# A Mamba and mixture-of-experts layer on one core: the order of the prologue, and one product with C for both halves of a step

## The chip, the core and the metric

One core of a Trainium2 chip runs the whole kernel. The metric is device microseconds, the median of several executions.

## What is computed

For 2 batches of 512 tokens, width 256, fp32 (cut to what matters):

```python
x  = L0_attn_x;  xn = layernorm(x)
# selective scan, state 16
x_dbl = xn @ W_xproj.T                    # 64 for delta, 16 for B, 16 for C
delta = softplus(x_dbl[..., :64] @ W_dt.T + b_dt)
dA = exp(delta[..., None] * -exp(A_log)); bx = delta[..., None] * B * xn[..., None]
h  = dA * h + bx;  y = (h * C).sum(state) # over the 512 tokens, one after the other
# experts: 8 of width 176, the best 2 by softmax; one shared of width 704
ffn = sum_e gate_e * (silu(xn @ Wg) * (xn @ Wu)) @ Wd  +  sigmoid(xn @ Wsg) * shared(xn)
out = x + y + D * xn + ffn
```

## The kernel before

Each engine has its program written out by hand, and semaphores tie them; an engine works strictly in the order of its program. Two kinds of work run interleaved.

**Chunks.** The 704 + 8 x 176 hidden units, with padding, are cut into 17 groups m of 128, and a chunk k is one group for one batch, 34 in all; `FFN` lists their order. TensorE does `up(k)` and `gated(k)`, six matmuls each (fp32 split into a high and a low part, so three products for each half of the width). ScalarE's `tanh(k)`, VectorE's `weigh_up(k)` (up times the routing gates) and `silu(k)`, GpSimd's `hidden(k)` (their product) follow, then TensorE's `down(k)`. The first `RAW` = 2 chunks have no gates yet: ScalarE's `raw_up` copies them out of PSUM and GpSimd's `weigh` multiplies later. Weights of group m lie in one of `WS` buffers: SyncE's `load_w`, ScalarE's `high_w` (rounding to the high part), GpSimd's `low_w` (the rest).

**Steps.** A step s is one of the 16 states of one batch, 32 in all, over both halves kc of the width (128 channels each) and all 512 tokens. ScalarE's `decay(s, kc)` writes the exponential into PSUM bank DA + kc; GpSimd's `drive(s)` makes bx from u and a broadcast row of B; VectorE's `scan(s, kc)` runs the recurrence in PSUM, `weigh_h(s, kc)` multiplies with the broadcast row of C; TensorE's `turn_y(s)` transposes the result and adds it into the output's banks. SyncE's `load_b` and `load_c` bring the rows, three buffers each, back from DRAM, where `save_rows(b)` has put them.

The main loop runs on every engine over k = 2 to 33 with s = k - 2 (TensorE: from 3; it does y(s), then down(k - 1), behind the projections of k).

**Prologue.** For each batch: layernorm (VectorE `measure`, `moments`, `roots`; ScalarE `root`), `normalise`, transposes `turn_x`, copies `turned_x`, `high_x`, `low_x`, then `project_x` and `copy_proj`, the router (`turn_small`, `logits`, `router_exp`, `route`, GpSimd's `replicate`, TensorE's `turn_gates`, ScalarE's `gates`), and softplus (`full_rank`, `soft_abs`, `soft_exp`, `soft_log`, `make_delta`, `make_u`). Batch 0's comes first; batch 1's is woven into the first chunks and the first iterations of the loop, at places that the `if k == ...` lines say. ScalarE's log is in another table set than tanh, so a table load comes before and after it. GpSimd normalises batch 1. `save_rows(1)` stands in SyncE's queue ahead of all rows from step 3 on.

Of the kernel before, what the change touches and what calls it, by code (L numbers as in the profile page):

```python
# [65 lines left out]
def build(nc, x, w, wproj, wdt, alog, dskip, consts, out):  # L66
    ctx = ExitStack()
    with ctx:
# [79 lines left out]
        xn_pool = sem("xn_pool")  # L148
# [45 lines left out]
        PROJ = (DA, ACC)  # L194
# [20 lines left out]
        @block.sync  # L215
        def _(sp):
            xv = x.rearrange("(t p) d -> p t d", p=P)
            ov = out.rearrange("(t p) d -> p t d", p=P)

            def load_w(m):  # L220
                if m >= WS:
                    sp.wait_ge(wl_ready, m - WS + 1)
                    sp.wait_ge(down_done, last_k(m - WS) + 1)
                sp.dma_start(w_r[:, m % WS, :], w[m]).then_inc(w_in[m % WS], 16)

            def save_rows(b):
                sp.wait_ge(proj_ready, b + 1)
                sp.dma_start(rows[b], proj[ROW_B:PR, b, :]).then_inc(rows_out[b], 16)

            def load_b(s):  # L230
                if s % N == 0:
                    sp.wait_ge(rows_out[s // N], 16)
                if s >= 3:
                    sp.wait_ge(bx_ready, KC * (s - 2))
                sp.dma_start(bb[:, s % 3, :], rows[s // N, s % N][None, :].to_broadcast([P, L]))\
                  .then_inc(b_in[s % 3], 16)

            def load_c(s):
                if s >= 3:
                    sp.wait_ge(hc_ready, KC * (s - 2))  # L240
# [36 lines left out]

        @block.gpsimd
        def _(pool):
# [38 lines left out]
            def normalise(b):  # L318
                pool.wait_ge(nm_ready, b + 1)
                for t in range(TB * b, TB * b + TB):  # L320
                    pool.tensor_scalar(xn[:, t, :], xt[:, t, :], mv[:, t, 0:1], rs[:, t:t + 1],  # L321
                                       ALU.subtract, ALU.mult).then_inc(xn_pool, 1)

# [33 lines left out]
            normalise(1)  # L357
            drive_first()
            replicate(0)
            weigh(0)  # L360
            hidden(0)
            drive(1)
            weigh(1)
            hidden(1)
            low_w(3)
            for k in range(RAW, NF):
# [3 lines left out]
                for m in range(4, CHUNKS):  # L370
# [14 lines left out]
        def _(act):  # L385
# [4 lines left out]
            def normalise():  # L390
                act.wait_ge(nm_ready, 1)
                for t in range(2, TB):
                    act.activation(xn[:, t, :], xt[:, t, :], ACT.Identity, bias=nm[:, t:t + 1], scale=rs[:, t:t + 1])\
                       .then_inc(xn_act, 1)
# [37 lines left out]
            def decay(s, kc):  # L432
# [6 lines left out]
                else:  # L439
                    act.wait_ge(hc_ready, KC * (s - 1) + kc + 1)  # L440
# [15 lines left out]
            normalise()  # L456
# [6 lines left out]
            act.activation(A[:, :], A[:, :], ACT.Exp).then_inc(A_exp, 1)  # L463
            high_w(1)
# [8 lines left out]
            tanh(0)  # L473
            decay(0, 1)
            turned_x(1)
            raw_up(1)
            high_x(1)
            tanh(1)
            gates(0)
            high_w(3)  # L480
            for k in range(RAW, NF):
                s = k - LEAD
                if s + 1 < S:
                    decay(s + 1, 0)
                for m in range(4, CHUNKS):
# [17 lines left out]
        def _(dve):  # L503
# [20 lines left out]
            def roots(b):  # L524
# [5 lines left out]
                link(dve.tensor_scalar(rt[:, t], rt[:, t], -0.5, 1.5, ALU.mult, ALU.add))  # L530
                link(dve.tensor_tensor(rs[:, t], rs[:, t], rt[:, t], ALU.mult))
# [31 lines left out]
            def logits(b):  # L563
                t = tiles(b)
                dve.wait_ge(sm_ps, b + 1)
                small = ps[:, PROJ[b], :].rearrange("p (t c) -> p t c", t=TB)[:, :, ROW_G:ROW_B]
                dve.tensor_copy(sm[:, t, :], small).then_inc(sm_copied, 1)
                dve.wait_ge(sm_copied, b + 1)
                link(dve.tensor_reduce(rmx[:, t], sm[:, t, 0:E], AX.X, ALU.max))
                dve.tensor_tensor(lg[:, t, 0:E], sm[:, t, 0:E], rmx[:, t, None].to_broadcast([P, TB, E]), ALU.subtract)  # L570
                dve.tensor_scalar(lg[:, t, E], sm[:, t, E], -1.0, 80.0, ALU.mult, ALU.min).then_inc(lg_ready, 1)

            def route(b):
# [11 lines left out]
                link(dve.tensor_tensor(ties[:, :, :, :], other, own, ALU.is_equal))  # L585
                link(dve.tensor_tensor(ties[:, :, :, :], ties[:, :, :, :],
# [12 lines left out]
            def weigh_h(s, kc):  # L599
                dve.wait_ge(scanned, KC * s + kc + 1)  # L600
                if kc == 0:
                    dve.wait_ge(c_in[s % 3], 16 * (s // 3 + 1))
                    if s >= 2:
                        dve.wait_ge(y_done, s - 1)
                dve.tensor_tensor(hc[:, s % 2, kc, :], ps[:, DA + kc, :], cc[:, s % 3, :], ALU.mult)\  # L605
                   .then_inc(hc_ready, 1)
# [39 lines left out]
            dve.wait_ge(A_exp, 1)  # L646
            dve.tensor_scalar(A[:, :], A[:, :], -1.0, None, ALU.mult).then_inc(A_ready, 1)
# [4 lines left out]
            route(0)  # L652
            silu(0)
            turned_x(1)
            for k in range(RAW, NF):
                s = k - LEAD
                scan(s, 0)
                weigh_h(s, 0)
                if k == 2:
                    silu(1)  # L660
                    copy_proj(1)
                scan(s, 1)
                weigh_h(s, 1)
                if k == 2:
                    logits(1)
                    for kc in range(KC):
                        low_x(1, kc)
                if k == 3:
                    route(1)
                weigh_up(k)  # L670
                silu(k)
                if k == 3:
                    for kc in range(KC):
                        make_delta(1, kc)
                if k in (6, 7):
                    make_u(1, k - 6)
# [4 lines left out]
        def _(pe):  # L681
            def turn_x(b):
                for j in range(TB):
                    if b:
                        pe.wait_ge(xn_pool, j + 1)
# [9 lines left out]
            def project_x(b):  # L695
                if b:
                    pe.wait_ge(delta_ready, KC)
# [6 lines left out]
            def full_rank(b, kc):  # L704
                pe.wait_ge(proj_ready, b + 1)
                if b:
                    pe.wait_ge(xl_ready, KC * (b + 1))
# [10 lines left out]
            def turn_gates(b):  # L718
                pe.wait_ge(delta_ready, KC * (b + 1))
                if b == 0:  # L720
                    pe.wait_ge(sm_copied, NB)
# [42 lines left out]
            def turn_y(s):  # L764
                b = s // N
                for kc in range(KC):
                    pe.wait_ge(hc_ready, KC * s + kc + 1)
# [34 lines left out]
            turn_y(0)  # L802
            down(1)
            for k in range(RAW + 1, NF):
# [3 lines left out]
                if k == RAW + 2:  # L808
# [58 lines left out]
```

## Time and profile before

| | |
|---|---|
| median of 3 executions | 223.91 us (223.67 to 224.48) |
| profiled execution | 224.14 us, of which 221.9 us are the profile's span |
| busy share of the span | TensorE 92%, VectorE 86%, GpSimd 74%, ScalarE 41% |
| granted TensorE clock, mean | 0.985 |
| on the chain that ended last | TensorE 71%, VectorE 14%, GpSimd 4%, DMA 3% |

A share of busy time is a mean over a prologue, in which the engines wait for one another, and a steady part. The chain of waits says which of them the end hangs on, stage by stage. A VectorE operation that waits for an access shows as a long one, not as idle time.

### The profile page before, as it was taken

The numbers are of one execution on the slowest core, as the hardware profiler recorded it, in microseconds if no ns is written. First come the engines' busy times: TensorE is split into PE (matmuls) and PEld (weight loads), VectorE is DVE, ScalarE is ACT, GpSimd is POOL, SyncE is SP. The second block draws the span as 40 slices with busy tenths as digits, with TensorE's granted clock in tenths as the row PEclk, the third lists the DMA queues.
The fourth block names the chain that finished last, engine by engine and source line by source line (L and its number), as shares of the span: only waits on it lengthen the run. The fifth ranks groups of instructions, "written<-read, shape, count | busy, mean of one in ns | idle before, by whom it ended". The sixth has DMA issues, their size and how long they took to land.

```text
span 221.9 us, 3068 instructions
## 1 busy us (share of the span) xinstructions
PE 203.6 (92%) x1014; PEld 164.9 (74%) x1014; DVE 191.3 (86%) x277; ACT 91.5 (41%) x149; POOL 164.9 (74%) x116
## 2 busy tenths in 40 slices
PE   7695869698799899999999999999999999999992
PEld 3243546587688688888888888888888888888871
DVE  2899845899997999999999998999999999999963
ACT  2698317921533353443434343434343434343310
POOL 4249805968667799999999999998896969696520
PEclk9998599999999999999999999999999999999999
DMA  6919003120215447171725344544526164310005
GB/s 199 337 58 251 0 11 95 50 73 22 95 51 173 123 164 252 24 240 49 211 73 190 107 153 109 154 122 139 172 93 192 68 192 133 113 62 3 0 0 189
DMA packets 14589, 26.31 MB, mean 119 GB/s; under 512 B 1645, under 2 KB 4142, under 8 KB 14574
## 3 DMA queue, kind: packets, MB, share of 16 engines
q1 hardware_dynamic: 14302, 25.86, 38.0%
q10 hardware_dynamic: 272, 0.26, 0.3%
q8 instruction: 8, 0.13, 0.3%
q14 instruction: 7, 0.06, 0.1%
HBM read 24.93 MB, written 1.18 MB: 118 GB/s over the span
## 4 chain that ended last, share of the span: by engine, by line
PE 71%; DVE 14%; issue 5%; POOL 4%; DMA 3%; ACT 1%; POOLq 1%; DVEq 0%; SPq 0%
PE ps L732 35%; PE ps L760 22%; PE ps L769 11%; DVE ps L596 4%; PE ps L700 2%; POOL xn L321 2%; DMA xt<-x 1%; DMA w_r<-w 1%; POOL bx L309 1%; DVE hc L605 1%; DVE gate L579 1%; PE ps L691 1%; DVE stats L514 1%; DVE proj L551 1%; DVE rt L530 1%
## 5 line engine op out<-in xcount | busy, mean ns | idle before, releaser
L596 DVE TENSOR_TENSOR_SCAN ps<-ps,bx 128x512 f32<-128x512 f32 x64 | 78.3, 1223 | 1.0 <-POOL bx L309 1.0
L309 POOL TENSOR_TENSOR bx<-u,bb 128x1024 f32<-128x1024 f32 x31 | 74.4, 2400 | 0.0
L441 ACT ACTIVATE ps<-delta,A 128x512 f32<-128x512 f32 x64 | 44.1, 689 | 65.4 <-DVE hc L605 65.4
L760 PE MATMUL ps<-w_r,hid 128*128 128x256 f32 x272 | 64.6, 380 | 2.4 <-POOL hid L339 2.4
L339 POOL TENSOR_TENSOR hid<-ag,qs 128x512 f32<-128x512 f32 x34 | 44.1, 1296 | 27.5 <-DVE ag L620 27.2
L732 PE MATMUL ps<-xh,wg_h 128*128 128x512 f32 x136 | 60.5, 445 | 0.6 <-DVE qs L613 0.6
L760 PEld LDWEIGHTS ps<-w_r,hid 128*128 128x128 f32 x272 | 49.0, 190 | 9.1 <-issue 3.8
L732 PE MATMUL ps<-xh,wg_l 128*128 128x512 f32 x136 | 53.8, 396 | 0.0
L732 PE MATMUL ps<-xl,wg_h 128*128 128x512 f32 x136 | 53.5, 393 | 0.0
L605 DVE TENSOR_TENSOR hc<-ps,cc 128x512 f32<-128x512 f32 x64 | 44.2, 691 | 2.2
L452 ACT ACTIVATE th<-ps 128x512 f32<-128x512 f32 x34 | 20.3, 597 | 40.1 <-PE ps L732 40.1
L769 PE MATMUL ps<-con,hc 128*128 128x128 f32 x256 | 33.7, 273 | 2.0 <-DVE hc L605 2.0
L620 DVE SCALAR_TENSOR_TENSOR ag<-th,ps 128x512 f32<-128x512 f32 x34 | 23.3, 686 | 13.5 <-ACT th L452 13.5
L769 PEld LDWEIGHTS ps<-con,hc 128*128 128x128 f32 x256 | 29.8, 140 | 6.6 <-DVE hc L605 2.6
L732 PEld LDWEIGHTS ps<-xh,wg_h 128*128 128x128 f32 x136 | 25.9, 190 | 6.4 <-issue 1.5
L732 PEld LDWEIGHTS ps<-xh,wg_l 128*128 128x128 f32 x136 | 25.8, 190 | 5.8
L732 PEld LDWEIGHTS ps<-xl,wg_h 128*128 128x128 f32 x136 | 25.9, 191 | 5.5 <-issue 0.5
L283 POOL TENSOR_TENSOR wg_l<-w_r,wg_h 128x512 fp32r<-128x512 f32 x17 | 21.8, 1282 | 10.8 <-ACT wg_h L409 10.8
L613 DVE TENSOR_TENSOR qs<-ps,cb 128x512 f32<-128x512 f32 x32 | 21.8, 681 | 2.6 <-POOL hid L339 2.6
L409 ACT ACTIVATE wg_h<-w_r 128x512 fp32r<-128x512 f32 x17 | 10.4, 618 | 1.7 <-DMA w_r<-w 1.7
L328 POOL TENSOR_TENSOR qs<-qs,cb 128x512 f32<-128x512 f32 x2 | 2.6, 1279 | 8.8 <-ACT cb L430 8.8
L691 PE MATMUL ps<-con,xn 128*128 128x128 f32 x16 | 3.4, 330 | 5.0 <-POOL xn L321 3.1
(72 smaller groups left out, 110.6 us busy)
## 6 DMA issues: line engine op xcount, KB each, us to landing
bb<-rows SPq DMA_DIRECT2D x32, 256.0 KB, 3.9
cc<-rows SPq DMA_DIRECT2D x32, 256.0 KB, 3.7
w_r<-w SPq DMA_DIRECT2D x17, 384.0 KB, 3.1
out<-xt SPq DMA_DIRECT2D x4, 256.0 KB, 2.2
xt<-x SPq DMA_DIRECT2D x1, 512.0 KB, 5.5
xt<-x ACTq DMA_DIRECT2D x1, 256.0 KB, 3.6
xt<-x SPq DMA_DIRECT2D x1, 256.0 KB, 3.3
dsk<-dskip SPq DMA_DIRECT2D x1, 128.0 KB, 6.6
```

The source lines that it names most:

```text
L283: pool.tensor_tensor(wg_l[:, s, :], w_r[:, s, 0:2 * KC * P], wg_h[:, s, :].bitcast(F32), ALU.subtract)\
L309: pool.tensor_tensor(bx[:, s % 2, :, :], u[:, :, tokens(b)], bs[:, None, :].to_broadcast([P, KC, L]), ALU.mult).then_inc(bx_ready, KC)
L339: pool.tensor_tensor(hid[:, k % 2, :], ag[:, k % 2, :], qs[:, k % 2, :], ALU.mult).then_inc(hid_ready, 1)
L441: act.activation(ps[:, DA + kc, :], delta[:, kc, tokens(b)], ACT.Exp, scale=A[:, kc * N + n:kc * N + n + 1]).then_inc(dA_ready, 1)
L452: act.activation(th[:, k % 2, :], ps[:, G, :], ACT.Tanh, scale=0.5).then_inc(th_ready, 1)
L596: dve.tensor_tensor_scan(ps[:, DA + kc, :], ps[:, DA + kc, :], bx[:, s % 2, kc, :], 0.0, ALU.mult, ALU.add).then_inc(scanned, 1)
L605: dve.tensor_tensor(hc[:, s % 2, kc, :], ps[:, DA + kc, :], cc[:, s % 3, :], ALU.mult)\
L613: dve.tensor_tensor(qs[:, k % 2, :], ps[:, U, :], cb[:, pattern(m), b, :], ALU.mult)\
L620: dve.scalar_tensor_tensor(ag[:, k % 2, :], th[:, k % 2, :], 1.0, ps[:, G, :], ALU.add, ALU.mult)\
L732: last = pe.matmul(ps[:, bank, :], gate_up(wt, m, which, kc), xs[:, kc, tokens(b)], start=kc == 0 and k == 0, stop=kc == KC - 1 and k == 2)
L760: last = pe.matmul(acc(b)[:, j, :], hid[:, k % 2, j * P:(j + 1) * P], w_r[:, m % WS, 2 * KC * P:], start=first and j % 2 == 0, stop=True, ...
L769: last = pe.matmul(acc(b)[:, j, kc * P:(kc + 1) * P], hc[:, s % 2, kc, j * P:(j + 1) * P], ident, is_transpose=True, start=False, stop=Tru ...
```

## The change

- Chunks: `WS` goes from 4 to 6, so six groups of batch 0 come first, then six of batch 1.
- Step: VectorE scans both halves, then does one product with C over 2 x 512 elements; `decay` of both halves waits for it, and both stand behind `tanh(k)`.
- Batch 1's layernorm products move from GpSimd to ScalarE. Its transposes, copies and projections move to iterations 2 to 4, its router and softplus to 4 to 6, `make_u` to 8 and 9.
- `silu(1)` and two `low_w` move ahead of the loop. `route` is cut into `compare` and `choose` with `silu` between them for batch 0. Some small VectorE operations are replaced. A's sign is turned on ScalarE. Batch 1's projection goes to another PSUM bank.

```diff
-WS = 4
+WS = 6
-FFN = [(m, b) for b in range(NB) for m in range(4)] + [(m, b) for m in range(4, CHUNKS) for b in range(NB)]
+FFN = [(m, b) for b in range(NB) for m in range(WS)] + [(m, b) for m in range(WS, CHUNKS) for b in range(NB)]
-        PROJ = (DA, ACC)
+        PROJ = (DA, ACC + 3)
@@ GpSimd
-            normalise(1)
             drive_first()
             replicate(0)
-            weigh(0)
-            hidden(0)
             drive(1)
-            weigh(1)
-            hidden(1)
-            low_w(3)
+            for k in range(RAW):
+                weigh(k)
+                hidden(k)
+                low_w(3 + k)
...
-                if k == 3:
+                if k == 6:
                     replicate(1)
@@ ScalarE
             act.activation(A[:, :], A[:, :], ACT.Exp).then_inc(A_exp, 1)
+            act.wait_ge(A_exp, 1)
+            act.activation(A[:, :], A[:, :], ACT.Copy, scale=-1.0).then_inc(A_ready, 1)
...
             tanh(0)
+            raw_up(1)
             decay(0, 1)
-            turned_x(1)
-            raw_up(1)
-            high_x(1)
+            normalise(TB, TB + 2)
             tanh(1)
+            normalise(TB + 2, NT)
+            high_w(3)
+            high_w(4)
             gates(0)
-            high_w(3)
             for k in range(RAW, NF):
                 s = k - LEAD
-                if s + 1 < S:
-                    decay(s + 1, 0)
...
                 tanh(k)
-                if k == 4:
+                if k == 2:
+                    turned_x(1)
+                    high_x(1)
+                if k == 6:
                     gates(1)
                 if s + 1 < S:
-                    decay(s + 1, 1)
-                if k == 2:
+                    for kc in range(KC):
+                        decay(s + 1, kc)
+                if k == 4:
                     router_exp(1)
                     for kc in range(KC):
                         soft_abs(1, kc)
@@ VectorE, roots and compare
-                link(dve.tensor_scalar(rt[:, t], rt[:, t], -0.5, 1.5, ALU.mult, ALU.add))
-                link(dve.tensor_tensor(rs[:, t], rs[:, t], rt[:, t], ALU.mult))
+                link(dve.scalar_tensor_tensor(rt[:, t], rt[:, t], -0.5, rs[:, t], ALU.mult, ALU.mult))
+                link(dve.scalar_tensor_tensor(rs[:, t], rs[:, t], 1.5, rt[:, t], ALU.mult, ALU.add))
...
-                link(dve.tensor_scalar(rsum[:, t, 1], eg[:, t, E], 1.0, None, ALU.add))
-                link(dve.reciprocal(rsum[:, t, :], rsum[:, t, :]))
-                dve.tensor_copy(gate[:, t, 0], rsum[:, t, 1])
+                link(dve.scalar_tensor_tensor(rsum[:, t, 1], eg[:, t, E], 1.0, eg[:, t, E], ALU.add, ALU.max))
+                link(dve.reciprocal(rsum[:, t, 0], rsum[:, t, 0]))
+                dve.reciprocal(gate[:, t, 0], rsum[:, t, 1])
@@ VectorE, order
-            def weigh_h(s, kc):
+            def weigh_h(s):
+                dve.wait_ge(scanned, KC * (s + 1))
...
+                dve.tensor_tensor(hc[:, s % 2, :, :], ps[:, DA:DA + KC, :],
+                                  cc[:, s % 3, None, :].to_broadcast([P, KC, L]), ALU.mult).then_inc(hc_ready, 1)
...
-            route(0)
+            compare(0)
             silu(0)
-            turned_x(1)
+            choose(0)
+            silu(1)
             for k in range(RAW, NF):
                 s = k - LEAD
-                scan(s, 0)
-                weigh_h(s, 0)
-                if k == 2:
-                    silu(1)
-                    copy_proj(1)
-                scan(s, 1)
-                weigh_h(s, 1)
-                if k == 2:
-                    logits(1)
+                for kc in range(KC):
+                    scan(s, kc)
+                weigh_h(s)
+                weigh_up(k)
+                silu(k)
+                if k == 2:
+                    turned_x(1)
+                if k == 3:
                     for kc in range(KC):
                         low_x(1, kc)
-                if k == 3:
-                    route(1)
-                weigh_up(k)
-                silu(k)
-                if k == 3:
+                if k == 4:
+                    copy_proj(1)
+                    logits(1)
+                if k == 5:
+                    compare(1)
+                    choose(1)
                     for kc in range(KC):
                         make_delta(1, kc)
-                if k in (6, 7):
-                    make_u(1, k - 6)
+                if k in (8, 9):
+                    make_u(1, k - 8)
@@ TensorE
             up(0)
             gated(0)
+            up(1)
+            gated(1)
+            up(2)
+            gated(2)
             turn_x(1)
-            up(1)
-            project_x(1)
-            gated(1)
-            turn_small(1)
-            up(2)
             turn_gates(0)
-            gated(2)
-            for kc in range(KC):
-                full_rank(1, kc)
-            down(0)
-            turn_y(0)
-            down(1)
             for k in range(RAW + 1, NF):
                 s = k - LEAD
                 up(k)
                 gated(k)
-                if k == RAW + 2:
+                if k == RAW + 1:
+                    down(0)
+                    down(1)
+                    turn_y(0)
+                if k == 4:
+                    project_x(1)
+                if k == 5:
+                    turn_small(1)
+                    for kc in range(KC):
+                        full_rank(1, kc)
+                if k == 6:
                     turn_gates(1)
                 turn_y(s)
                 down(k - 1)
```

## Rows read from the trace of the kernel before

**Rows 1.** Chain of waits, in order of time: start us, us, what.
```profile
81.88 2.74 PE ps L732 x12
84.61 0.87 PE ps L769 x8
85.49 1.73 PE ps L760 x8
...
204.84 2.75 PE ps L732 x12
```

**Rows 2.** Busy time by window, chunk 9 to chunk 33: columns as its head line.
```profile
core 0: us, PE busy (x) PEld busy (x) DVE busy (x) ACT busy (x) POOL busy (x), PEclk, DMA share, GB/s
...
81.52:209.84 128.32, 128.32 (x675) 110.47 (x673) 118.72 (x145) 51.00 (x83) 110.77 (x68) 1.00 0.41 124
```

**Rows 3.** Timeline, one steady period: start us, us, engine, line, tiles [idle before <-releaser].
```profile
153.96 1.03 PE L769 MATMUL ps<-con,hc 128*128 128x128 f32 x8
154.15 0.60 ACT L452 ACTIVATE th<-ps 128x512 f32<-128x512 f32 x1 [0.88 <-PE ps L732]
154.65 0.69 ACT L441 ACTIVATE ps<-delta,A 128x512 f32<-128x512 f32 x1
154.79 0.69 DVE L620 SCALAR_TENSOR_TENSOR ag<-th,ps 128x512 f32<-128x512 f32 x1 [0.33 <-ACT th L452]
...
155.39 1.22 DVE L596 TENSOR_TENSOR_SCAN ps<-ps,bx 128x512 f32<-128x512 f32 x1
```

**Rows 4.** Groups by line, 13 to 82 us: busy us, mean ns | idle.
```profile
L605 DVE TENSOR_TENSOR hc<-ps,cc 128x512 f32<-128x512 f32 x15 | 10.4, 691 | 0.5
...
L584 DVE TENSOR_TENSOR beats<-pr 128x256 f32<-128x256 f32 x2 | 0.8, 424 | 0.1
```

**Rows 5.** Timeline of ScalarE at chunk 6.
```profile
67.65 0.63 ACT L409 ACTIVATE wg_h<-w_r 128x512 fp32r<-128x512 f32 x1 [1.75 <-DMA w_r<-w]
```

**Rows 6.** DMA issues: KB each, median us to landing.
```profile
bb<-rows SPq DMA_DIRECT2D x32, 256.0 KB, 3.9
```

**Rows 7.** Timeline of VectorE and GpSimd, 13 to 48 us.
```profile
13.74 2.56 POOL L283 TENSOR_TENSOR wg_l<-w_r,wg_h 128x512 fp32r<-128x512 f32 x2 [3.01 <-ACT wg_h L409]
...
13.94 1.13 DVE L529 TENSOR_TENSOR rt<-rt,ve 128x4 f32<-128x4 f32 x1
...
45.70 2.41 POOL L309 TENSOR_TENSOR bx<-u,bb 128x1024 f32<-128x1024 f32 x1
...
46.04 2.09 DVE L579 COPY gate<-rsum 128x4 f32<-128x4 f32 x1
```

**Rows 8.** Timeline of VectorE at chunk 2.
```profile
38.45 0.69 DVE L613 TENSOR_TENSOR qs<-ps,cb 128x512 f32<-128x512 f32 x1 [2.62 <-POOL hid L339]
```

**Rows 9.** Timeline of TensorE: first projection of chunks 3, 4 and 9.
```profile
45.05 0.59 PE L732 MATMUL ps<-xh,wg_h 128*128 128x512 f32 x1
...
51.37 0.47 PE L732 MATMUL ps<-xh,wg_h 128*128 128x512 f32 x1 [0.60 <-DVE qs L613]
...
81.52 0.58 PE L732 MATMUL ps<-xh,wg_h 128*128 128x512 f32 x1
```

**Rows 10.** Timeline of TensorE: project_x(0).
```profile
10.23 1.94 PE L700 MATMUL ps<-xnT,wproj_s 128*106 128x512 f32 x4 [0.30 <-DVE xnT L542]
```

**Rows 11.** Timeline of ScalarE: batch 1's router exponential and softplus.
```profile
38.07 0.23 ACT L425 ACTIVATE eg<-lg 128x36 f32<-128x36 f32 x1
38.20 1.09 ACT L413 ACTIVATE soft<-ps 128x512 f32<-128x512 f32 x2
...
39.15 1.17 ACT L417 ACTIVATE soft<-soft 128x512 f32<-128x512 f32 x2
...
40.34 1.28 ACT L421 ACT_TABLE_LOAD   x1
...
41.63 1.15 ACT L421 ACTIVATE soft<-soft 128x512 f32<-128x512 f32 x2
```

**Rows 12.** Busy time by window: columns as in Rows 2, PEclk the granted clock.
```profile
20.00:21.00 1.00, 0.25 (x2) 0.01 (x1) 0.90 (x7) 0.99 (x2) 1.00 (x1) 1.00 1.03 381
21.00:22.00 1.00, 0.69 (x2) 0.29 (x2) 0.97 (x3) 0.73 (x2) 1.00 (x2) 0.54 0.78 285
...
27.00:28.00 1.00, 1.00 (x2) 0.30 (x1) 0.10 (x1) 0.62 (x1) 0.00 (x0) 0.55 0.00 0
```

More of the change, by code:

```diff
@@ L147, in build @@
         xn_act = sem("xn_act")
-        xn_pool = sem("xn_pool")
         xnT_ps = sem("xnT_ps")
@@ L239, in load_c @@
                 if s >= 3:
-                    sp.wait_ge(hc_ready, KC * (s - 2))
+                    sp.wait_ge(hc_ready, s - 2)
                 sp.dma_start(cc[:, s % 3, :], rows[s // N, N + s % N][None, :].to_broadcast([P, L]))\
@@ L316, in drive_first @@
                     pool.tensor_tensor(bx[:, 0, kc, :], u[half(0, kc)], bb[:, 0, :], ALU.mult).then_inc(bx_ready, 1)
[L318 to L322, printed above, removed]
             def weigh(k):
@@ L369, in _ @@
                     drive(s + 1)
-                for m in range(4, CHUNKS):
+                for m in range(5, CHUNKS):
                     if first_k(m) - 2 == k:
                         low_w(m)
-                if k == 3:
+                if k == 6:
                     replicate(1)
@@ L388, in root, with normalise @@
                 act.activation(sd[:, tiles(b)], ve[:, tiles(b)], ACT.Sqrt).then_inc(sd_ready, 1)
-            def normalise():
-                act.wait_ge(nm_ready, 1)
-                for t in range(2, TB):
+            def normalise(lo, hi):
+                act.wait_ge(nm_ready, lo // TB + 1)
+                for t in range(lo, hi):
                     act.activation(xn[:, t, :], xt[:, t, :], ACT.Identity, bias=nm[:, t:t + 1], scale=rs[:, t:t + 1])\
@@ L439, in decay @@
                 else:
-                    act.wait_ge(hc_ready, KC * (s - 1) + kc + 1)
+                    act.wait_ge(hc_ready, s)
                 act.activation(ps[:, DA + kc, :], delta[:, kc, tokens(b)], ACT.Exp,
@@ L455, in _ @@
             root(0)
-            normalise()
+            normalise(2, TB)
             high_w(0)
@@ L473, in _ @@
             tanh(0)
+            raw_up(1)
             decay(0, 1)
-            turned_x(1)
-            raw_up(1)
-            high_x(1)
+            normalise(TB, TB + 2)
             tanh(1)
+            normalise(TB + 2, NT)
+            high_w(3)
+            high_w(4)
             gates(0)
-            high_w(3)
             for k in range(RAW, NF):
                 s = k - LEAD
-                if s + 1 < S:
-                    decay(s + 1, 0)
-                for m in range(4, CHUNKS):
+                for m in range(5, CHUNKS):
                     if first_k(m) - 2 == k:
@@ L566, in logits @@
                 small = ps[:, PROJ[b], :].rearrange("p (t c) -> p t c", t=TB)[:, :, ROW_G:ROW_B]
+                dve.tensor_scalar(lg[:, t, E], small[:, :, E], -1.0, 80.0, ALU.mult, ALU.min)
                 dve.tensor_copy(sm[:, t, :], small).then_inc(sm_copied, 1)
@@ L569, in logits, with compare @@
                 link(dve.tensor_reduce(rmx[:, t], sm[:, t, 0:E], AX.X, ALU.max))
-                dve.tensor_tensor(lg[:, t, 0:E], sm[:, t, 0:E], rmx[:, t, None].to_broadcast([P, TB, E]), ALU.subtract)
-                dve.tensor_scalar(lg[:, t, E], sm[:, t, E], -1.0, 80.0, ALU.mult, ALU.min).then_inc(lg_ready, 1)
-            def route(b):
+                dve.tensor_tensor(lg[:, t, 0:E], sm[:, t, 0:E], rmx[:, t, None].to_broadcast([P, TB, E]),
+                                  ALU.subtract).then_inc(lg_ready, 1)
+            def compare(b):
                 t = tiles(b)
@@ L585, in route, with choose @@
                 link(dve.tensor_tensor(ties[:, :, :, :], other, own, ALU.is_equal))
+            def choose(b):
+                t = tiles(b)
                 link(dve.tensor_tensor(ties[:, :, :, :], ties[:, :, :, :],
@@ L597, in scan @@
                                        ALU.mult, ALU.add).then_inc(scanned, 1)
-            def weigh_h(s, kc):
[L600 to L606, printed above, removed]
+            def weigh_h(s):
+                dve.wait_ge(scanned, KC * (s + 1))
+                dve.wait_ge(c_in[s % 3], 16 * (s // 3 + 1))
+                if s >= 2:
+                    dve.wait_ge(y_done, s - 1)
+                dve.tensor_tensor(hc[:, s % 2, :, :], ps[:, DA:DA + KC, :],
+                                  cc[:, s % 3, None, :].to_broadcast([P, KC, L]), ALU.mult).then_inc(hc_ready, 1)
             def weigh_up(k):
@@ L645, in _ @@
             roots(1)
-            dve.wait_ge(A_exp, 1)
-            dve.tensor_scalar(A[:, :], A[:, :], -1.0, None, ALU.mult).then_inc(A_ready, 1)
             logits(0)
@@ L684, in turn_x @@
                     if b:
-                        pe.wait_ge(xn_pool, j + 1)
+                        pe.wait_ge(xn_act, j + 3)
                     elif j < 2:
@@ L696, in project_x @@
                 if b:
-                    pe.wait_ge(delta_ready, KC)
+                    pe.wait_ge(xl_ready, KC * NB)
                 for kc in range(KC):
@@ L705, in full_rank @@
                 pe.wait_ge(proj_ready, b + 1)
-                if b:
-                    pe.wait_ge(xl_ready, KC * (b + 1))
+                if b and kc:
+                    pe.wait_ge(sm_copied, NB)
                 pe.matmul(ps[:, Z[b] + kc, :], wdt_s[:, kc, :], proj[0:R + 1, b, :], start=True, stop=True)\
@@ L765, in turn_y @@
                 b = s // N
+                pe.wait_ge(hc_ready, s + 1)
                 for kc in range(KC):
-                    pe.wait_ge(hc_ready, KC * s + kc + 1)
                     for j in range(TB):
```

2 lines of the change are left out of this document (removed).

## The prediction

> **What bounds the kernel now.** I read the chain of waits first. From 81.5 us to chunk 33's projections it is TensorE alone, the same three pieces 24 times [rows 1]: twelve projections 2.75, eight y transposes 0.87, eight down products 1.73, together 5.35 us. The window view agrees: 128.32 us of TensorE in 128.32 [rows 2]. The timeline of one period then shows who follows whom [rows 3]: VectorE idles 0.33 before the silu product, which waits for tanh, which waits for TensorE; the next step's first scan starts 0.60 after that product. So the steady part is TensorE's, with VectorE 0.3 behind it, and the change removes no matmul there. What is open is when chunk 9 starts, at 81.52 before. Had TensorE never waited after chunk 0's start at 14.95, it would be near 67: nine chunks' projections 24.7, eight downs 13.8, seven y transposes 6.1, some 7.7 for batch 1's transposes and small products. The change is worth the shift of chunk 9, plus what the period and the tail do.
>
> **The tail.** The last silu waits for tanh and that for TensorE, as before: 0.
>
> **The period.** The merged product: 128x256 costs 0.424, 128x512 costs 0.691 [rows 4]; the slope gives 0.691 + 2 x 0.267 = 1.23 for 128x1024, for two that take 1.30 by their starts and end. Bounds 1.07 (four times the slope, no overhead) and 1.38 (twice 0.691); I take the slope with the overhead once, as both widths show one. VectorE ends at most 0.15 earlier, TensorE is not touched. Both exponentials now follow tanh: the first would run from 154.65 to 155.34, where the next scan starts at 155.39 already [rows 3]. The cover is 0.05, and behind it the 0.33 of slack. Sum for 24 periods: 0. The Trainium skill (Advanced Engine Details and Errata, The Read-Write Bubble) says that SBUF and PSUM latency shows as a bubble between instructions and asks for tiles of 512 or 1024 elements; the two widths agree. By that rule the merge would pay in each step, which makes a rival below.
>
> **Six weight buffers.** ScalarE's rounding of chunk 4's weights waited 1.75 for its DMA, with tanh queued behind [rows 5]; chunks 7 and 8 start 6.45 apart instead of 5.35, so 1.1 goes. The two more loads at the start stand ahead of batch 0's rows in SyncE's queue. A b row takes 3.9 to land [rows 6]; issued at 14.65, it would be wanted at 19.1, so between 0 and 1 us of delay, hidden or not; I take 0.5 on the first drive.
>
> **Batch 0, to chunk 4.** A's negation moves from VectorE (0.17) to ScalarE (0.25 with its wait), ahead of two weight roundings that have room. GpSimd's four normalisations (5.9 us) go to ScalarE, two ahead of tanh(1), where it waits for TensorE anyway, two behind it, 0.6 each and done before TensorE comes to turn_x(1): 0. So the first drive starts at 19.1 to 19.6 for 22.71, while VectorE makes u and routes. Small VectorE operations, 0.16 alone, ran 1.13 to 2.09 when a GpSimd product ran, and ended with it [rows 7]. The rewritten scalar_tensor_tensor has two SBUF inputs, as has the tensor_tensor that was held at 13.94; I take no gain from the rewriting, bounds 0 and 1.1. The Trainium skill (SBUF — State Buffer, Who interferes with whom) says the same: with two SBUF inputs, or in a 2-port mode, VectorE is blocked by a GpSimd instruction that reads SBUF. For compare(0) I take 0.9 of it, between 0 and 1.7.
> silu(0) then starts at 23.3. TensorE: up(1) 18.85 to 20.25, gated(1) behind silu(0) 24.0 to 25.4, up(2), gated(2) to 28.2, turn_x(1) to 29.3, turn_gates(0) to 30.3. GpSimd: drive(1) to 29.6, weigh(0) and hidden(0), 1.28 each, from 30.5: 33.05; low_w(3) 34.3. VectorE has finished step 0 at 30.3 and waits for hidden(0), as it did for 2.62 before [rows 8]; that costs nothing, since up(3) waits for low_w(3) longer. up(3) starts at 34.35 for 45.05 [rows 9]: 10.7 ahead. turned_x(1) and high_x(1) stand before the exponentials of step 1 and hold its scans to 37.3; TensorE wants their result at 41.5: 0. gated(3), down(0), down(1), y of steps 0 and 1 and down(2) bring up(4) to 44.1 for 51.37: 7.3 ahead. Behind gated(4) stands project_x(1), 1.94 less 0.2 of overlap [rows 10]. Its end, P from here on, is 44.1 + 2.75 + 1.75 = 48.6.
>
> **Batch 1, chunks 4 to 8: where the lead goes.** VectorE has logits(1) in iteration 4 right behind copy_proj(1), but its source, TensorE's turn_small(1), stands in iteration 5 behind turn_y(2) 0.87, down(3) 1.73, up(5) and gated(5) 1.37 each and itself 0.6: P + 5.9. VectorE idles some 5.1 there, scan(3) queued behind. SyncE has the b row of step 3 behind save_rows(1), which waits for copy_proj(1): P + 0.8, the issues, 3.9 to land; drive(3) runs from P + 5.1 to P + 7.5 and holds logits' subtraction to its end. Two scans 2.35 and the product 1.26: P + 11.4; turn_y(3), down(4): up(6) at P + 14.0.
> ScalarE meanwhile has router_exp, two each of abs and exp, a table load, two logs and a second load: 0.23 + 1.09 + 1.17 + 1.28 + 1.15 + 1.28 = 6.2 [rows 11], from P + 7.8, and tanh(5) is queued behind it: its end P + 14.6, silu(5) P + 15.3.
> VectorE then has compare(1) and choose(1), 3.2 together, and make_delta 1.28 ahead of scan(4). hidden(5) and drive(5), 1.28 and 2.4, run on GpSimd at that time and nearly all of it has two SBUF inputs: 3.3 of blocking, between 0 and 3.7. P + 23.1. Scans and product P + 26.5, turn_y(4) and down(5): up(7) at P + 29.2; two periods on, up(9) at P + 39.9. TensorE idles from P + 7.6 to 11.4 and from P + 16.8 to 23.1. make_u(1), 2 x 0.6 in iterations 8 and 9, passes VectorE's slack by 0.4, within the error of all this.
> With P = 48.6 chunk 9 starts at 88.5, 7.0 later than before.
>
> **The clock.** The granted clock was 1.00 up to 21 us, with TensorE busy 0.98 us of the last three; from 22 it was 0.50, the 1.2 GHz level, and came back in 27 to 28 after five busy ones [rows 12]. A projection took 0.43 in it for 0.23. Idle stretches of 2.0 and 2.1 us (30.2 and 41.3) left it at 1.00. The new ones are 3.7 (from 20.3), 4.05 (30.3), 3.8 and 6.3 us. A fall costs half of the 5.2 us that its return took, if TensorE's work is on the path: after the second stretch it runs without a break to P, 2.6; after the third ScalarE's chain is later anyway, 0; after the fourth turn_y(4), down(5) and up(7) are on it, 2.55. After the first 2.3, but that is the shortest and only 2.8 without the blocking in compare(0), so I take none there. Sum 5.1, bounds 0 and 7.5.
>
> **Sum.** 7.0 + 5.1 = 12.1 (the 1.1 of the buffers is in it: the walk has no such wait). The profiled execution took 224.14 (span 221.9 and 2.24 around it), so 236.3; the median is 0.23 below it: 236.
>
> **Rivals.**
> The clock holds or little is blocked: 7.0 with no fall, and 3 to 4 less without the blocking in logits(1) and compare(1). +3 to +9, say 230. For it: idle stretches of 2.1 cost nothing, and blocking needs coincidence in time. Against: two stretches are over 4. Chance 0.25.
> All stretches fall and a wait more: over +14.5, say 239. 0.10.
> The lead is kept, faster: up(4) is 7.3 ahead, and before only 81.52 - 51.37 = 30.15 lay from there to chunk 9; with that the time is 216.8. It decides at 37.4: above it, slower. My walk has 44.4, of which 4.2 is blocking, so 40.2 without any. For it: silu, gates and hidden of batch 0 come early, and the same ScalarE chain stood in the old prologue. 0.07.
> VectorE bounds the period, so that the merge counts: 25 steps less 0.07 to 0.15, up to 3.7 off, 232 with the rest as forecast. Against: it idles 0.33 a period and TensorE not at all. 0.05, of which 0.01 faster.
> Lead and loss cancel within 0.5% (1.1 us, about what a measurement of this kernel tells from no change): 0.03.
> The forecast itself, +9 to +14.5: 0.50.
>
> **How the numbers follow.** Faster 0.08, same 0.04, slower 0.88. Forecast 236. The range, 227.5 to 240, goes from the low rival without its lowest end (+3.6) to all falls and 1.7 on top.
>
> **What would show it.** Right: up(3) near 34 to 37 and up(4) near 44 to 47, well ahead; VectorE idle for 5 us behind copy_proj(1); tanh(5) 14 us after project_x(1) ends, right behind a table load; chunk 6's projections done long before batch 1's gate transposes; up(9) at 93 to 94; periods of 5.35 after it, VectorE's idle in them longer by up to 0.15; granted clock 0.5 for some us near 35 and near 75. Wrong: no wait of VectorE in iteration 4, up(9) before 81.5, or a period off 5.35 by 0.03 or more (0.7 us over 24).

## The result, and the profile after

| | before | after |
|---|---|---|
| median | 223.88 us (223.67 to 224.48) | 235.44 us (234.24 to 237.24, 4 executions) |
| ratio | | 1.0518, 95% interval 1.0439 to 1.0598: slower |
| profiled execution | 224.14, span 221.9 | 236.24, span 234.3 |
| granted clock, mean | 0.985 | 0.945 |

11.6 us slower; 236 was forecast, in a range of 227.5 to 240.

The chain of waits after, from batch 1's small transposes on (start us, us, what). [rows 1] shows the same view of before, which was all TensorE from chunk 9 on:

```profile
57.92 0.38 PE ps L712 x4
...
58.84 1.54 DVE lg L567
...
60.64 0.97 ACT soft L404 x2
...
65.13 1.28 ACT L443
66.43 0.61 ACT th L443
...
69.17 2.56 DVE beats L581
...
74.87 2.26 DVE ps L596 x2
...
78.44 1.97 PE ps L765 x8
80.40 2.68 PE ps L756 x8
83.08 2.77 PE ps L728 x12
```

From 58 to 78 us it is not on TensorE at all: small operations of the router, softplus on ScalarE, the router's comparison, the scan. From 97 us on it is TensorE's alone up to the tail, the same three pieces as before:

```profile
206.54 2.74 PE ps L728 x12
209.28 0.87 PE ps L765 x8
210.16 1.73 PE ps L756 x8
211.89 2.75 PE ps L728 x12
```

Where TensorE waited, in its own timeline (start us, us, engine, line, tiles, [idle before <- releaser]). The first projections of chunks 3, 4, 5, 6, 7, 9 and 10 stand in it too; [rows 9] has 3, 4 and 9 of before:

```profile
23.43 0.50 PE L728 MATMUL ps<-xh,wg_h 128*128 128x512 f32 x1 [3.20 <-DVE ag L619]
...
35.48 0.76 PE L728 MATMUL ps<-xh,wg_h 128*128 128x512 f32 x1 [4.33 <-POOL wg_l L282]
...
47.73 0.58 PE L728 MATMUL ps<-xh,wg_h 128*128 128x512 f32 x1
...
50.66 1.88 PE L698 MATMUL ps<-xnT,wproj_s 128*106 128x512 f32 x4
...
54.79 0.59 PE L728 MATMUL ps<-xh,wg_h 128*128 128x512 f32 x1
...
64.08 1.97 PE L765 MATMUL ps<-con,hc 128*128 128x128 f32 x8 [4.07 <-DVE hc L604]
...
68.73 0.59 PE L728 MATMUL ps<-xh,wg_h 128*128 128x512 f32 x1
...
74.93 1.65 PE L721 MATMUL ps<-con,rep 128*128 128x128 f32 x8 [3.08 <-DVE delta L552]
78.44 1.97 PE L765 MATMUL ps<-con,hc 128*128 128x128 f32 x8 [1.86 <-DVE hc L604]
...
82.73 0.58 PE L728 MATMUL ps<-xh,wg_h 128*128 128x512 f32 x1
...
93.47 0.58 PE L728 MATMUL ps<-xh,wg_h 128*128 128x512 f32 x1
...
99.22 0.58 PE L728 MATMUL ps<-xh,wg_h 128*128 128x512 f32 x1
```

Chunk 3 starts 9.6 us ahead of before (35.48 for 45.05), chunk 4 3.6 ahead (47.73 for 51.37; down(0), down(1) and y of step 0 now lie between them), chunk 5 4.05 ahead (54.79 for 58.84), chunk 6 4.5 behind (68.73 for 64.21), chunk 7 13.2 behind (82.73 for 69.55), chunk 9 11.95 behind (93.47 for 81.52). The lead of the six batch 0 chunks is there, and is lost between chunks 5 and 7.

VectorE in those iterations, and GpSimd's products with a row of B beside it, each from its own timeline:

```profile
52.58 0.75 DVE L547 TENSOR_SCALAR proj<-ps,con 106x512 f32<-106x512 f32 x1 [0.40 <-PE ps L698]
58.32 0.17 DVE L563 TENSOR_SCALAR lg<-ps 128x4 f32<-128x4 f32 x1 [4.99 <-PE ps L712]
...
58.84 1.53 DVE L567 TENSOR_TENSOR lg<-sm,rmx 128x32 f32<-128x32 f32 x1
...
67.06 0.69 DVE L619 SCALAR_TENSOR_TENSOR ag<-th,ps 128x512 f32<-128x512 f32 x1 [2.43 <-ACT th L443]
...
69.17 2.56 DVE L581 TENSOR_TENSOR beats<-pr 128x256 f32<-128x256 f32 x1
```

```profile
57.98 2.34 POOL L308 TENSOR_TENSOR bx<-u,bb 128x1024 f32<-128x1024 f32 x1 [8.86 <-issue]
...
69.05 2.41 POOL L308 TENSOR_TENSOR bx<-u,bb 128x1024 f32<-128x1024 f32 x1
```

VectorE waited 4.99 us for the small transposes and 2.43 for tanh behind the softplus chain, and a comparison of 0.42 took 2.56 beside GpSimd's drive(5): it ended at 71.73, the product at 71.46. Being held is not new, though. In the kernel before, two small operations of batch 1's router were held for 2.95 us together, the one in [rows 7] and this one:

```profile
44.59 1.19 DVE L577 TENSOR_SCALAR rsum<-eg 128x4 f32<-128x4 f32 x1
```

There TensorE then waited only 0.60 [rows 9]. What is new is that TensorE has little left to do meanwhile: it idled 3.08 and 1.86 (74.93 and 78.44 above).

The granted clock by window (columns as in [rows 2], the third value from the end is the clock):

```profile
24.00:25.00 1.00, 1.00 (x4) 0.82 (x3) 0.78 (x3) 0.00 (x0) 0.08 (x1) 0.59 0.00 0
27.00:28.00 1.00, 1.00 (x5) 0.81 (x4) 1.00 (x2) 1.00 (x3) 1.00 (x1) 0.71 0.00 0
...
34.00:35.00 1.00, 0.00 (x0) 0.00 (x0) 0.71 (x2) 0.00 (x0) 1.00 (x2) 0.71 0.00 0
41.00:42.00 1.00, 1.00 (x5) 0.83 (x5) 1.00 (x3) 1.00 (x2) 0.00 (x0) 0.88 0.00 0
61.00:62.00 1.00, 0.00 (x0) 0.00 (x0) 1.00 (x2) 1.00 (x3) 1.00 (x2) 0.86 0.56 170
...
75.00:76.00 1.00, 1.00 (x7) 0.89 (x8) 1.00 (x2) 0.29 (x1) 0.41 (x2) 0.69 0.09 16
```

Before, the clock was at 0.50 once ahead of the steady part, for some 7 us [rows 12]. After, it is there four times: 24.2 to 27.6, 34.4 to 41.2, 61.7 to 68.6 and 75.4 to 82.2.

### The profile page after: what moved, and what is told of

Its sections match the earlier page's. It is cut to its first block, busy times and chain, and to the rows that moved or that the text cites. A ratio compares the mean times of both kernels' runs of the same rounds, so it can differ in the third digit from the quotient of the medians.

```text
span 234.3 us, 3032 instructions
## 1 busy us (share of the span) xinstructions
PE 210.5 (90%) x1014; PEld 170.6 (73%) x1014; DVE 187.5 (80%) x244; ACT 91.5 (39%) x154; POOL 159.0 (68%) x112
## 3 DMA queue, kind: packets, MB, share of 16 engines
q1 hardware_dynamic: 14302, 25.86, 34.9%
## 4 chain that ended last, share of the span: by engine, by line
PE 73%; DVE 15%; issue 4%; ACT 3%; DMA 1%; POOL 1%; POOLq 1%; DVEq 0%
PE ps L728 37%; PE ps L756 23%; PE ps L765 11%; DVE ps L596 3%; PE ps L698 2%; DMA xt<-x 1%; DVE u L557 1%; DVE beats L581 1%; DVE hc L604 1%; PE ps L689 1%; DVE delta L552 1%; ACT th L443 1%; DVE lg L567 1%; DVE pr L577 1%; DVE stats L510 1%
## 5 line engine op out<-in xcount | busy, mean ns | idle before, releaser
L596 DVE TENSOR_TENSOR_SCAN ps<-ps,bx 128x512 f32<-128x512 f32 x64 | 74.8, 1215 | 4.6 <-POOL bx L308 2.9
L756 PE MATMUL ps<-w_r,hid 128*128 128x256 f32 x272 | 66.8, 391 | 0.2 <-POOL hid L332 0.2
L756 PEld LDWEIGHTS ps<-w_r,hid 128*128 128x128 f32 x272 | 51.4, 199 | 6.9 <-issue 0.6
L728 PE MATMUL ps<-xh,wg_l 128*128 128x512 f32 x136 | 54.9, 403 | 0.0
L728 PE MATMUL ps<-xl,wg_h 128*128 128x512 f32 x136 | 54.6, 402 | 0.0
L432 ACT ACTIVATE ps<-delta,A 128x512 f32<-128x512 f32 x64 | 41.5, 684 | 1.2 <-DVE hc L604 1.2
L765 PE MATMUL ps<-con,hc 128*128 128x128 f32 x256 | 34.9, 282 | 6.1 <-DVE hc L604 6.1
L604 DVE TENSOR_TENSOR hc<-ps,cc 128x1024 f32<-128x1024 f32 x32 | 39.2, 1224 | 1.1
L771 PE MATMUL ps<-warm 128*128 128x512 bf16 x22 | 8.1, 535 | 1.3 <-POOL warm L346 1.3
L771 PEld LDWEIGHTS ps<-warm 128*128 128x128 bf16 x22 | 2.8, 130 | 5.9 <-issue 4.4
```

The source lines that it names most:

```text
L432: act.activation(ps[:, DA + kc, :], delta[:, kc, tokens(b)], ACT.Exp, scale=A[:, kc * N + n:kc * N + n + 1]).then_inc(dA_ready, 1)
L596: dve.tensor_tensor_scan(ps[:, DA + kc, :], ps[:, DA + kc, :], bx[:, s % 2, kc, :], 0.0, ALU.mult, ALU.add).then_inc(scanned, 1)
L604: dve.tensor_tensor(hc[:, s % 2, :, :], ps[:, DA:DA + KC, :], cc[:, s % 3, None, :].to_broadcast([P, KC, L]), ALU.mult).then_inc(hc_ready, 1)
L728: last = pe.matmul(ps[:, bank, :], gate_up(wt, m, which, kc), xs[:, kc, tokens(b)], start=kc == 0 and k == 0, stop=kc == KC - 1 and k == 2)
L756: last = pe.matmul(acc(b)[:, j, :], hid[:, k % 2, j * P:(j + 1) * P], w_r[:, m % WS, 2 * KC * P:], start=first and j % 2 == 0, stop=True, ...
L765: last = pe.matmul(acc(b)[:, j, kc * P:(kc + 1) * P], hc[:, s % 2, kc, j * P:(j + 1) * P], ident, is_transpose=True, start=False, stop=Tru ...
```

## The experiments

The kernels were timed on several chips, each beside the kernel before (223.64 to 223.89). The theory: the whole loss is the prologue's, in three parts that come one after the other: the order of batch 1's chain, the fallen clock, and VectorE held by GpSimd. Its rivals are that the merged step costs the time, or that the amount of work does, in whatever order it stands.

**The step alone, on the kernel before** (`e1_merge_only`).

```diff
                 scan(s, 0)
-                weigh_h(s, 0)
...
                 scan(s, 1)
-                weigh_h(s, 1)
+                weigh_h(s)
@@ ScalarE
                 tanh(k)
...
+                    for kc in range(KC):
+                        decay(s + 1, kc)
```

> The kernel before with only the step's part of the change: both scans, then one product of 2 x 512 elements, both exponentials behind tanh; prologue and chunk order as before (scan and product of step 0 moved behind one another where the old prologue had work between them). Theory (TensorE bounds the period): period 5.35, VectorE's idle in it 0.15 longer, prologue within 1 us: 223.9, between 223.3 and 224.9. Rival (VectorE bounds the period): 3.7 less, 220.2. Rival (the exponentials behind tanh delay the scans): period longer by up to 0.3, 7 us more.

Measured 224.11, ratio 1.002 (0.9999 to 1.004). One period of it, from the timeline:

```profile
153.82 0.60 ACT L452 ACTIVATE th<-ps 128x512 f32<-128x512 f32 x1 [3.01 <-PE ps L729]
154.32 1.29 ACT L441 ACTIVATE ps<-delta,A 128x512 f32<-128x512 f32 x2
154.46 0.69 DVE L618 SCALAR_TENSOR_TENSOR ag<-th,ps 128x512 f32<-128x512 f32 x1 [0.55 <-ACT th L452]
...
155.06 2.34 DVE L595 TENSOR_TENSOR_SCAN ps<-ps,bx 128x512 f32<-128x512 f32 x2
...
157.44 1.23 DVE L603 TENSOR_TENSOR hc<-ps,cc 128x1024 f32<-128x1024 f32 x1
...
159.17 0.60 ACT L452 ACTIVATE th<-ps 128x512 f32<-128x512 f32 x1 [3.56 <-PE ps L729]
```

The product takes 1.23 as worked out. The scan starts 1.24 behind tanh's start, exactly as in [rows 3]; VectorE's idle time grew from 0.33 to 0.55, a little more than the 0.15 expected, and the period stays 5.35 (153.82 to 159.17). The saving is real and goes into idle time.

**The step undone, in the new prologue** (`e5_split`): the edit of the run above, the other way round, on the changed kernel.

> The changed kernel with the step's part undone: a product for each half, the first half's exponential ahead of tanh again; the new prologue stays. Theory: the whole loss is the prologue's, so 235.4 (235 to 236.5: the products cost VectorE 0.15 a step more while it is on the path, seven steps, 1 at most). Rival (part of the loss is the merged step): 2 us or more less, 233.

Measured 235.99 (234.74 to 237.31), the changed kernel's time within its scatter. With the run above, the merged step neither gains nor costs, so the loss is the prologue's.

**Six buffers alone, on the kernel before** (`e7_ws6`).

```diff
-WS = 4
+WS = 6
```

> The kernel before with six weight buffers, chunk order unchanged. Theory: ScalarE's wait of 1.75 us for the weights of chunk 4 goes, chunks 7 and 8 come 5.35 apart instead of 6.45: 1.1 less, 222.8. Rival (two more loads ahead of the rows delay the first drive): 0 to 1 more, 224.4.

Measured 222.64, ratio 0.9962 (0.9944 to 0.9979): 1.0 less. ScalarE's 1.75 us of waiting for the weights [rows 5] is gone (they are those of group 4, which chunk 8 uses first), and chunks 7 and 8 start 5.53 apart for 6.45. ScalarE's timeline at that place:

```profile
65.03 0.61 ACT L409 ACTIVATE wg_h<-w_r 128x512 fp32r<-128x512 f32 x1
66.52 0.60 ACT L452 ACTIVATE th<-ps 128x512 f32<-128x512 f32 x1 [0.88 <-PE ps L732]
```

**Batch 1's small transposes one iteration earlier** (`e2_small_early`).

```diff
                 if k == 4:
                     project_x(1)
-                if k == 5:
                     turn_small(1)
                     for kc in range(KC):
                         full_rank(1, kc)
```

> The changed kernel with turn_small(1) and full_rank(1) moved from TensorE's iteration 5 to 4, right behind project_x(1). Theory (the order of batch 1's chain costs): VectorE's wait of 4.99 us behind copy_proj(1) falls to under 1, ScalarE's softplus chain runs under chunk 5 and tanh(5) is no longer late. But drive(3) still waits for its row, so scan(3) moves little; what is won is the wait for tanh(5), about 2.4 us: 233. Rival (only the clock and the blocking cost, the order is covered): 235.4, no change.

Measured 234.01 (233.37 to 234.33), 1.4 less for 2.4 expected. The wait behind copy_proj(1) is 0.7 for 4.99 (the copy ends at 53.01, the logits start at 53.69). But step 3's product still ends near 64, as in the changed kernel: scan(3) waits 6.05 us for drive(3), whose row is late.

**Batch 1's rows saved later** (`e3_rows_late`).

```diff
-            save_rows(1)
             for k in range(NF):
                 s = k - LEAD
+                if k == 6:
+                    save_rows(1)
```

> The changed kernel with save_rows(1) moved in SyncE's queue from ahead of the loop to iteration 6, so that the rows of steps 3 to 6 don't wait for copy_proj(1). Theory: VectorE still waits 5 us for turn_small(1), so scan(3) comes no earlier for it; only drive(3) no longer blocks the logits' subtraction (1.53 us for 0.19), which is worth 1.35: 234.0. Rival (the row is what is late for step 3, not the small transposes): 3 us or more, 232.

Measured 234.25 (233.41 to 234.93), 1.2 less for 1.35 expected. The subtraction takes 0.19 for 1.53; the wait ahead of it stays.

**Both** (`e4_both`).

> Both moves at once. Theory: each wait hid behind the other, so the sum is more than the parts: chunk 7 starts 5.5 us earlier than in the changed kernel, 230 (228 to 231). Rival (independent costs): the two single gains added, at most 3.8, 231.6 or more. Rival (VectorE's amount of work in iteration 5 sets it, whatever the order): under 2.

Measured 232.06 (231.53 to 232.57): 3.4 less, outside the range expected. By the medians it is the added gains (2.6) and little more, so the rival of independent costs comes nearer; in the profiled executions chunk 7 starts 4.2 earlier (78.54 for 82.73), between the two. silu(5) ends 4.65 earlier (63.10 for 67.75); behind it VectorE was held as long as ever, and the clock was at 0.50 from 68.2 to 78.5, over the whole of y(4) and down(5). VectorE's timeline of this kernel:

```profile
64.55 2.54 DVE L582 TENSOR_TENSOR beats<-pr 128x256 f32<-128x256 f32 x1
```

**TensorE kept busy in the first two idle stretches** (`e6_wake`).

```diff
             up(1)
+            wake(13, ACC + 2)
             gated(1)
...
             turn_gates(0)
+            pe.wait_ge(cb_ready, 2)
+            wake(15)
```

> The changed kernel with empty bf16 matmuls put into TensorE's first two idle stretches (13 behind up(1) into a free bank, 15 behind turn_gates(0) once ScalarE has copied the gates), so that it doesn't idle there. No result depends on them. Theory (the fallen clock in 24 to 27 and 35 to 41 us lies on the path): project_x(1) ends 4.3 us earlier (1.6 and 2.7) and all behind it, 231.1; granted clock 1.00 up to 60 us. Rival (the time at the lower clock is covered by GpSimd's and VectorE's chains): no change, 235.4.

Measured 231.77 (231.15 to 232.13): 3.7 less. The windows of the run:

```profile
20.00:28.00 8.00, 7.51 (x32) 4.45 (x32) 6.84 (x16) 5.82 (x11) 4.27 (x9) 1.00 0.23 85
34.00:42.00 8.00, 7.80 (x42) 6.59 (x41) 6.26 (x8) 4.59 (x7) 6.78 (x6) 1.00 0.00 1
60.00:64.00 4.00, 2.65 (x11) 2.47 (x12) 3.36 (x9) 3.56 (x5) 1.93 (x2) 0.50 0.32 112
```

Matmuls whose results nobody reads take 3.7 us off. Chunk 3 starts at 34.46 for 35.48 and chunk 4 at 44.04 for 47.73, which are the 34.35 and 44.1 of my walk without any fall. In the two later stretches every PSUM bank was in use and no such matmuls stand there: the clock still falls, at 57.6, ahead of the 60 that I had expected, and at 71.2.

**GpSimd's drive(5) behind replicate(1)** (`e8_drive_late`).

```diff
-                if 0 < s < S - 1:
+                if 0 < s < S - 1 and k != 6:
                     drive(s + 1)
...
                 if k == 6:
                     replicate(1)
+                    drive(5)
```

> The changed kernel with GpSimd's drive(5) put behind replicate(1) in iteration 6 instead of ahead of it, so that it doesn't run beside compare(1). Theory (VectorE is held by GpSimd's product): the comparison that took 2.56 us takes 0.42, and all behind it comes 2.1 earlier: 233.3. Rival (the long comparison is the profile's way of showing something else, or hidden(6) is late next): 235.4.

Measured 234.89 (232.92 to 235.71), which by its median is 0.55 less and doesn't settle it. VectorE's timeline shows the mechanism at once:

```profile
67.17 0.88 DVE L578 TENSOR_TENSOR pr<-eg,rsum 128x32 f32<-128x32 f32 x1
68.08 0.42 DVE L582 TENSOR_TENSOR beats<-pr 128x256 f32<-128x256 f32 x1
```

0.42 for 2.56 (the 0.88 ahead of it still runs beside hidden(5)). The executions of both kernels lie in two groups by their mean granted clock. At 0.945 to 0.947 the changed kernel has 236.24 and 237.24, this one 235.23, 234.79, 235.0 and 235.71: 1.6 less by the means. At 0.956 to 0.960 it is 234.63 and 234.24 against 232.92 and 233.46: 1.2 less. So the gain is about 1.4 of the 2.1 held, from few executions. In its profile the chain itself gains the whole of it: from the end of silu(5) to the end of make_delta(1) it takes 4.98 for 7.12.

**All four** (`e9_all`): the edits of the four runs above together.

> All four repairs of the changed kernel at once: the small transposes and full-rank products in iteration 4, the rows of steps 3 to 6 ahead of save_rows(1), matmuls in the first two idle stretches, drive(5) behind replicate(1). Theory (three separate causes one after the other: order, clock, blocking): the single gains of 3.4, 3.7 and 1.5 add up, 226.8, between 226 and 228. Rival (they cover each other): 229 or more.

Measured 226.23 (225.93 to 226.52), ratio 1.0099: 9.2 less, for 8.6 by adding (3.4, 3.7, 1.5). The three repairs add up to within 0.6 and together take off 9.2 of the 11.6 us. The causes are not wholly separate: behind 42 us this kernel's clock is at 0.50 once (66.3 to 73.1) and the changed kernel's twice, so the repairs of the order and of the blocking came with a fall less.

**Batch 1's chain rebuilt** (`e10_rebuilt`). Nothing is taken out; the same calls stand elsewhere.

```diff
@@ TensorE, behind gated(k)
                 if k == RAW + 1:
+                    project_x(1)
                     down(0)
+                    turn_small(1)
+                    for kc in range(KC):
+                        full_rank(1, kc)
                     down(1)
                     turn_y(0)
...
-                if k == 6:
+                if k == 5:
                     turn_gates(1)
@@ VectorE
                 weigh_h(s)
+                if k == 2:
+                    turned_x(1)
+                if k == 4:
+                    compare(1)
+                    choose(1)
                 weigh_up(k)
                 silu(k)
...
+                if k == 2:
+                    for kc in range(KC):
+                        low_x(1, kc)
+                if k == 3:
+                    copy_proj(1)
+                    logits(1)
+                if k == 4:
+                    for kc in range(KC):
+                        make_delta(1, kc)
```

ScalarE's router exponential and softplus go to iteration 3, its gates to 5, GpSimd's replicate(1) to 4; save_rows(1) stays late and the matmuls in the first two idle stretches stay.

> The changed kernel with batch 1's chain one iteration earlier and away from what waits for it: project_x(1) behind gated(3), the small transposes behind down(0), logits in iteration 3, router exponential and softplus in ScalarE's iteration 3, compare and choose between product and weigh_up of iteration 4, gates in 5; late save_rows(1) and matmuls in the first two idle stretches kept. Theory (the lead of the six batch 0 chunks is real and was lost only in batch 1's chain): TensorE keeps on from chunk 3, chunk 6 starts near 60 us for 64.2 before and 68.7 after, chunk 9 near 77, time 219.3 (218 to 222), under the kernel before. Rival (batch 1's amount of work on VectorE costs this much wherever it stands): 224 or more.

Measured 219.71 (219.62 to 219.83), ratio to the kernel before 0.9807 (0.9781 to 0.9833). It beats both, the kernel before by 1.9%, where the interval leaves open whether it is 2%. Chunk 6 starts at 60.85, chunk 9 at 76.92; the granted clock's mean is 0.996, with no fall ahead of the very end. VectorE's timeline, with GpSimd's drive(2) running from 42.33 to 44.68:

```profile
42.34 2.38 DVE L568 TENSOR_TENSOR lg<-sm,rmx 128x32 f32<-128x32 f32 x1
44.78 2.35 DVE L597 TENSOR_TENSOR_SCAN ps<-ps,bx 128x512 f32<-128x512 f32 x2
...
48.39 1.12 DVE L575 SCALAR_TENSOR_TENSOR rsum<-eg 128x4 f32<-128x4 f32 x1
```

VectorE is still held twice (2.38 and 1.12), but the first time by drive(2), for which the scan would have waited anyway.

**The same without the matmuls in the idle stretches** (`e11_rebuilt_no_wake`).

> As the rebuilt order, without the matmuls in the idle stretches. Theory: the clock falls in the first two stretches again and is on the path to chunk 4 as in the changed kernel: 3.7 more than the run with them, 223. Rival (with the new order something else is late there): within 1 of it.

Measured 223.34 (221.44 to 223.68): 3.6 more than with them. Here too two groups stand: four executions at a mean clock of 0.983 to 0.984 take 221.4 to 222.2, eight at 0.975 to 0.977 take 223.3 to 223.7, 1.8 more by the means. The profiled one is of the faster group: its clock is at 0.50 once, from 32.0 to 38.8, and not at all behind the first stretch. Against the kernel before this order alone is at 0.9956 (0.9929 to 0.9983), 0.55 us less, so most of the 4.2 that the run above gains on it comes with the empty matmuls. No run puts such matmuls into the kernel before, whose own fall of 6.8 us [rows 12] could be worth up to half of that; how much of the 4.2 needs the new order stays open.

## Why the prediction was right

Times in us; P is the end of project_x(1).

| step of the prediction | forecast | after |
|---|---|---|
| period, and the merged product | 5.35, 1.23 | 5.35, 1.22 |
| silu(0) starts | 23.3 | 22.69 |
| chunk 3 starts | 34.35 | 35.48 |
| chunk 4 starts (with the second fall) | 46.7 | 47.73 |
| P (with the second fall) | 51.2 | 52.54 |
| VectorE waits for the small transposes | 5.1 | 4.99 |
| tanh(5) starts | P + 14.0 | P + 13.9 |
| silu(5) ends | P + 15.3 | P + 15.2 |
| make_delta(1) ends | P + 23.1 | P + 22.3 |
| chunk 7 starts (with the fourth fall) | P + 31.75 | P + 30.2 |
| chunk 9 starts | 93.65 | 93.47 |
| profiled execution | 236.3 | 236.24 |

The mechanism held at each step: the steady part is TensorE's, the lead is real, and logits(1), the softplus chain ahead of tanh(5) and compare(1) ahead of scan(4) lose it. That the sum came out within 0.1 is partly luck, for several terms were off and cancelled. By an estimate from the rows below, the clock cost 6.3 for the 5.1 of the forecast (1.7, 2.9 and 1.7 for the first, second and fourth fall), and the walk without it 5.7 for 7.0.

- **The first fall of the clock**, which I took at 0, happened after an idle stretch of 3.2 us; half of its 3.4 us is 1.7. It is why chunk 3 is 1.1 late although silu(0) was 0.6 early.
- **The second fall** covered TensorE's work from 35.48 to 41.24, half of which is 2.9, for 2.6.
- **The blocking ahead of silu(0)** was 0.66 on u and 0.7 on pr, 1.36 together, where I had taken 0.9 in compare(0); silu(0) was 0.6 early even so.
- **The blocking in logits and compare(1)** was 1.34 and 0.7 + 2.1, against 0.9 to 1.0 and 3.3.
- **The fourth fall** made TensorE's y transposes and down products take 4.3 for 2.6, which is 1.7 for the 2.55 that I took: the clock was back when chunk 7 started.
- **make_u(1)** in iterations 8 and 9 cost 0.4, which I had named and left out: chunk 10 is 12.35 later than before, chunk 9 11.95.

The rewriting of small products earned nothing in batch 1's layernorm, as taken: a scalar_tensor_tensor over 4 elements ran 1.22 (15.12 to 16.34) and ended with GpSimd's product (16.32), as the operation in its place had done before. That is what the Trainium skill (SBUF — State Buffer, Who interferes with whom) says of two SBUF inputs. What the Trainium skill says on wide tiles (Advanced Engine Details and Errata, The Read-Write Bubble) was also right about the operation, 1.22 for two that took 1.30, but earned no time, since VectorE isn't what bounds the period.

The rivals: "the lead is kept" was wrong for this order, yet right about the lead: the rebuilt order starts chunk 9 at 76.92 for 81.52, without the empty matmuls at 78.84. "VectorE bounds the period" fell with the step alone, at 1.002. "The clock holds or little is blocked" was wrong here: the clock fell four times and VectorE was held. What spoke for it, that idle stretches of 2.1 us cost nothing, didn't hold in each execution either (last section).

Open: 2.4 of the 11.6 us, the difference between all four repairs and the kernel before, weren't taken apart further. That they lie in batch 1's place as a whole is argued and not shown: moving it, with the same amount of work, takes 6.5 more off (226.23 to 219.71), but the fall at 66.3 us goes with it.

## What to carry to other kernels

When work is moved within hand-ordered engine programs, write down for each consumer the iteration and place of its producer on the other engine; a consumer in iteration 4 whose producer stands in iteration 5 is a wait of a whole iteration with everything queued behind it. The wider operation gained nothing here, since its engine didn't bound the period, so read the idle time of that engine in one period first. And waits of TensorE such as these, from 2 us up, can cost twice: once themselves, once in the half clock that may follow, which empty matmuls avoided here.

## What was not expected of the hardware

Whether the clock falls after an idle stretch of one and the same length differs between executions. The changed kernel's profile has 0.57 over 24 to 28 us behind an idle stretch of 3.20; that of `e3_rows_late`, whose TensorE program is the same up to there, has 1.00 behind one of 3.21. The fall isn't bound to such long waits either. The kernel before kept its clock behind 2.12 us ahead of chunk 3, and `e7_ws6`, with the same TensorE program, lost it behind 2.13: it was at 0.50 from 43.2 to 46.7, and the same eight down products took 3.19 for 1.97. TensorE's timeline of before, then of `e7_ws6`:

```profile
43.43 1.97 PE L760 MATMUL ps<-w_r,hid 128*128 128x256 f32 x8 [2.12 <-POOL hid L339]
```

```profile
42.66 3.19 PE L760 MATMUL ps<-w_r,hid 128*128 128x256 f32 x8 [2.13 <-POOL hid L339]
```

In `e1_merge_only` the clock fell at 32.2, 1.4 us behind the wait of 2.07 that in the kernel before had left it at 1.00. The length of a fall differs too: behind the same wait of 4.33 the changed kernel's clock was low from 34.4 to 41.2, that of `e8_drive_late` from 34.9 to 38.3.

Much of these kernels' scatter goes with it: the rebuilt kernel with the empty matmuls stays within 0.21 us. The two groups of executions lie 2.3 us apart in the changed kernel (means 236.7 and 234.4) and 1.8 in the rebuilt one without them (223.5 and 221.7). By an estimate from spans and mean clocks, the slower groups spent 4.9 and 3.4 us more at the half clock, and half of that is 2.4 and 1.7. Whether it was one fall more or a longer one isn't known, as one execution of each kernel was profiled.

Which of VectorE's operations is held was a matter of hundredths of a microsecond. In `e7_ws6` the first product of the layernorm's correction started at 13.73, just behind GpSimd's at 13.72, and ran 1.28; in the kernel before both started at 13.74, it ran 0.16, and the next one was held instead.
